# Key and value rows gathered by an adding transfer onto two copies of the edge product, with the weighing on VectorE and the picking masks on ScalarE

## The edit

A buffer of units takes the place of the gathered rows and of the sums. ScalarE copies the edge product from PSUM twice, side by side, into a unit pair (`lay`); the indirect transfer then adds the key and value rows onto it in SBUF (`compute_op=ALU.add`), so the addition on VectorE goes. A pair overlaps that of five steps before: its value part lies where the earlier step's keys were. The copy and the product run four steps ahead of the dot products. The masks that pick queries move from GpSimd to ScalarE, in two activations, and the weighing of the values from ScalarE (four activations) to VectorE (a small copy and one product).

```diff
     CH, QUAD = 8, 4
     PACE = 2
     LAG = BATCH + 8 * PACE
-    NV, NG, NE, R = LAG + 4, 6, 6, 4
+    NG, AHEAD, NE, R = 5, 4, 6, 4
+    CHAIN = (LAG + AHEAD) // NG + 2
...
-        kv = ph.sb("kv", [P, NG, 2 * D])
-        kvj = ph.sb("kvj", [P, 2 + NV, H, HV])
+        units = ph.sb("units", [P, NG, CHAIN + 1, D])
         vals = ph.sb("vals", [P, R, VALS])
         mask = ph.sb("mask", [P, R, P])
         apart = ph.sb("apart", [P, 2, P])
+        spots_apart = ph.sb("spots_apart", [P, QUAD * P])
...
+        def place(i):
+            return i % NG, CHAIN - 1 - i // NG % CHAIN
+
+        def keys(i):
+            chain, at = place(i)
+            return units[:, chain, at, :].rearrange("p (h c) -> p h c", h=H)
+
+        def values(i):
+            chain, at = place(i)
+            return units[:, chain, at + 1, :].rearrange("p (h c) -> p h c", h=H)
+
+        def keys_and_values(i):
+            chain, at = place(i)
+            return units[:, chain, at:at + 2, :]
 
...
-                def pick_rows(c):
-
-                    e.wait_ge(spots_got[c // 2 % 2], 16 * (c // 4 + 1))
-                    if c >= 2:
-                        e.wait_ge(q_done, (c - 1) * QUAD)
-                    e.tensor_scalar(pick[:, c % 2, :], spots[:, c // 2 % 2, c % 2 * QUAD * P:(c % 2 + 1) * QUAD * P],
-                                    k["own"][:, 0:1], None, ALU.is_equal).then_inc(picked, 1)
-
-                e.memset(kvj[:], 1.0).then_inc(ones_set, 1)
                 for i in range(T):
-                    u = i % NG
-                    if i % QUAD == 2:
-                        pick_rows(i // QUAD)
-                    if i >= NG:
-                        e.wait_ge(kvj_done, i - NG + 1)
-                    e.indirect_dma_start(out=kv[:, u, :], out_offset=None,
-                                         **rows_of(kv_rows, k["src"][:, i:i + 1])).then_inc(kv_got[u], 16)
-                e.wait_ge(ones_set, 1)
+                    e.wait_ge(laid, i + 1)
+                    e.indirect_dma_start(out=keys_and_values(i).rearrange("p t d -> p (t d)"), out_offset=None,
+                                         compute_op=ALU.add,
+                                         **rows_of(kv_rows, k["src"][:, i:i + 1])).then_inc(kv_got[i % NG], 16)
 
...
                     if i >= 2:
-                        e.wait_ge(kvj_done, i - 1)
+                        e.wait_ge(laid, i - 1)
...
-                edge_product(0)
+                for i in range(AHEAD):
+                    edge_product(i)
                 query(0)
                 for i in range(END):
+                    if i + AHEAD < T:
+                        edge_product(i + AHEAD)
                     if i + 1 < T:
-                        edge_product(i + 1)
                         query(i + 1)
...
                 def logits(i):
                     j, r = i // BATCH, i % BATCH + 1
                     e.wait_ge(kv_got[i % NG], 16 * (i // NG + 1))
-                    e.wait_ge(e_done, i + 1)
-                    if i >= 2:
-                        e.wait_ge(dots_done, i - 1)
-                    if i >= NV:
-                        e.wait_ge(weighed, i - NV + 1)
-                    ka, va = i % 2, 2 + i % NV
-                    by_head_kv = "p t (h c) -> p t h c"
-                    e.tensor_tensor(kvj[:, ka:va + 1:va - ka, :, 0:C],
-                                    kv[:, i % NG, :].rearrange("p (t d) -> p t d", t=2).rearrange(by_head_kv, h=H),
-                                    pe_e[i % 2][:, 0:D].unsqueeze(1).to_broadcast([P, 2, D]).rearrange(by_head_kv, h=H),
-                                    ALU.add).then_inc(kvj_done, 1)
-                    e.wait_ge(kvj_done, i + 1)
                     e.wait_ge(q_done, i + 1)
                     if j >= 2:
                         e.wait_ge(flat_done, j - 1)
                     for h in range(H):
-                        hs = slice(h * C, h * C + C)
-                        dot = e.tensor_tensor_reduce(kvj[:, ka, h, 0:C], kvj[:, ka, h, 0:C], pe_q[i % 2][:, hs], 1.0, 0.0,
-                                                     ALU.mult, ALU.add, logit[:, j % 2, h, r:r + 1])
+                        dot = e.tensor_tensor_reduce(keys(i)[:, h, :], keys(i)[:, h, :], pe_q[i % 2][:, h * C:(h + 1) * C],
+                                                     1.0, 0.0, ALU.mult, ALU.add, logit[:, j % 2, h, r:r + 1])
                     dot.then_inc(dots_done, 1)
 
...
+                def weigh(n):
+                    b, r = n // BATCH, n % BATCH + 1
+                    weight = ex[:, b % 2, :, r]
+                    by_node = vals[:, n % R, :].rearrange("p (h c) -> p h c", h=H)
+                    e.wait_ge(ex_done, b + 1)
+                    if n >= R:
+                        e.wait_ge(summed, n - R + 1)
+                    e.tensor_copy(by_node[:, :, C], weight)
+                    e.tensor_tensor(by_node[:, :, 0:C], values(n), weight.unsqueeze(2).to_broadcast([P, H, C]),
+                                    ALU.mult).then_inc(weighed, 1)
+
...
                         drop_less_one(i - LAG)
+                        weigh(i - LAG)
 
             @block.scalar
             def _(e):
-                for i in range(END):
-                    j, step = step_at(i)
+                def lay(i):
+
+                    e.wait_ge(e_done, i + 1)
+                    if i >= NG:
+                        e.wait_ge(dots_done, i - NG + 1)
+                    if i >= NG * (CHAIN - 1):
+                        e.wait_ge(weighed, i - NG * (CHAIN - 1) + 1)
+                    e.activation(keys_and_values(i), pe_e[i % 2][:, 0:D].unsqueeze(1).to_broadcast([P, 2, D]),
+                                 ACT.Copy).then_inc(laid, 1)
+
+                def pick_rows(c):
+
+                    e.wait_ge(spots_got[c // 2 % 2], 16 * (c // 4 + 1))
+                    if c:
+                        e.wait_ge(picked, c)
+                    e.activation(spots_apart[:], spots[:, c // 2 % 2, c % 2 * QUAD * P:(c % 2 + 1) * QUAD * P], ACT.Square,
+                                 bias=k["own"][:, 0:1], scale=-1.0).then_inc(spots_done, 1)
+                    e.wait_ge(spots_done, c + 1)
+                    if c >= 2:
+                        e.wait_ge(q_done, (c - 1) * QUAD)
+                    e.activation(pick[:, c % 2, :], spots_apart[:], ACT.Relu, bias=k["one"][:, 0:1],
+                                 scale=-1.0).then_inc(picked, 1)
+
+                def make_mask(n):
+                    if n >= 2:
+                        e.wait_ge(masked, n - 1)
+                    e.activation(apart[:, n % 2, :], k["iota"][:], ACT.Square, bias=k["local"][:, n:n + 1],
+                                 scale=-1.0).then_inc(apart_done, 1)
+                    e.wait_ge(apart_done, n + 1)
+                    if n >= R:
+                        e.wait_ge(summed, n - R + 1)
+                    e.activation(mask[:, n % R, :], apart[:, n % 2, :], ACT.Relu, bias=k["one"][:, 0:1],
+                                 scale=-1.0).then_inc(masked, 1)
+
+                def softmax(j, step):
...
-                    n = i - LAG
-                    if 0 <= n < T:
-                        b, r = n // BATCH, n % BATCH + 1
-                        if n >= 2:
-                            e.wait_ge(masked, n - 1)
-                        e.activation(apart[:, n % 2, :], k["iota"][:], ACT.Square, bias=k["local"][:, n:n + 1],
-                                     scale=-1.0).then_inc(apart_done, 1)
-                        e.wait_ge(apart_done, n + 1)
-                        if n >= R:
-                            e.wait_ge(summed, n - R + 1)
-                        e.activation(mask[:, n % R, :], apart[:, n % 2, :], ACT.Relu, bias=k["one"][:, 0:1],
-                                     scale=-1.0).then_inc(masked, 1)
-                        e.wait_ge(ex_done, b + 1)
-                        for h in range(H):
-                            by_weight = e.activation(vals[:, n % R, h * HV:(h + 1) * HV], kvj[:, 2 + n % NV, h, :], ACT.Copy,
-                                                     scale=ex[:, b % 2, h, r:r + 1])
-                        by_weight.then_inc(weighed, 1)
+
+                lay(0)
+                lay(1)
+                pick_rows(0)
+                for i in range(2, AHEAD):
+                    lay(i)
+                for i in range(END):
+                    if i + AHEAD < T:
+                        lay(i + AHEAD)
+                    if i % QUAD == 1 and i // QUAD + 1 < T // QUAD:
+                        pick_rows(i // QUAD + 1)
+                    j, step = step_at(i)
+                    if j is not None:
+                        softmax(j, step)
+                    if 0 <= i - LAG < T:
+                        make_mask(i - LAG)
```

(12 more changed lines are left out.)

## The computation

```python
def _tconv(x, src, dst, edge_attr, Wq, bq, Wk, bk, Wv, bv, We, Ws, bs):
    n = x.shape[0]                                # 6250, H = 4 heads of C = 64
    q = (x @ Wq + bq).reshape(n, H, C)
    k = (x @ Wk + bk).reshape(n, H, C)
    v = (x @ Wv + bv).reshape(n, H, C)
    e = (edge_attr @ We).reshape(-1, H, C)        # 194 attributes per edge
    kj = k[src] + e
    vj = v[src] + e
    logits = jnp.einsum('ehc,ehc->eh', q[dst], kj) / np.sqrt(C)
    m = jax.lax.stop_gradient(jax.ops.segment_max(logits, dst, num_segments=n))
    ex = jnp.exp(logits - m[dst])
    denom = jax.ops.segment_sum(ex, dst, num_segments=n)
    a = ex / (denom[dst] + 1e-16)
    agg = jax.ops.segment_sum(vj * a[:, :, None], dst, num_segments=n)
    return agg.reshape(n, H * C) + x @ Ws + bs
...
h = jax.nn.relu(_tconv(x, src, dst, edge_attr, Wq1, ...))
return _tconv(h, src, dst, edge_attr, Wq2, ...)
```

## Baseline

| quantity | before |
|---|---|
| median of 3 runs | 5481.44 us (5479.96 to 5486.07) |
| profiled execution | 5480.99 us, span 5479.2 us |
| PE busy | 4413.7 us (81%) |
| VectorE (DVE) busy | 4198.9 us (77%) |
| ScalarE (ACT) busy | 2981.6 us (54%) |
| GpSimd (POOL) busy | 3148.7 us (57%) |
| DMA, mean rate | 170 GB/s |

### Its profile

The page is one execution under the profiler, slowest core; times in us unless marked ns, Lnnn a source line. Parts: engine busy times, 40 slices in busy tenths (PEclk is TensorE's granted clock), DMA queues, the critical chain, the costliest instruction groups (busy, mean ns, idle before and its releaser), DMA issues. The chain is left out here.

```text
span 5479.2 us, 107747 instructions
## 1 busy us (share of the span) xinstructions
PE 4413.7 (81%) x17898; PEld 3261.8 (60%) x17898; DVE 4198.9 (77%) x21714; ACT 2981.6 (54%) x10810; POOL 3148.7 (57%) x3046
## 2 busy tenths in 40 slices
PE   3665655557979999999999997889999999999981
PEld 1333333334557777777777774567777777777760
DVE  4444444445878888888889985789898888889977
ACT  0000000001327888788888886058887888878882
POOL 5666666662066666666666661266666666666640
PEclk8777677778999999999999997999999999999985
DMA  2333333334566676666667672676666666666744
GB/s 65 102 103 102 102 101 102 102 102 130 168 200 199 201 205 204 197 203 204 202 200 205 198 206 88 187 214 202 199 207 199 202 201 205 204 200 203 205 131 141
DMA packets 590058, 930.04 MB, mean 170 GB/s; under 512 B 95970, under 2 KB 415464, under 8 KB 589397
## 3 DMA queue, kind: packets, MB, share of 16 engines
q0 software_dynamic: 173760, 546.82, 34.6%
q1 hardware_dynamic: 415638, 376.34, 22.8%
HBM read 851.46 MB, written 71.34 MB: 168 GB/s over the span
## 5 line engine op out<-in xcount | busy, mean ns | idle before, releaser
L1108 POOL DMA_INDIRECT e_kv<-kv,src x1664 | 1620.6, 974 | 813.4 <-DVE e_kvj L1213 372.1
L1354 ACT ACTIVATE e_vals<-e_kvj,e_ex 128x65 f32<-128x65 f32 x6656 | 1762.8, 336 | 0.0
L1213 DVE TENSOR_TENSOR e_kvj<-e_kv,e_e 128x512 f32<-128x512 f32 x1664 | 1124.7, 676 | 196.5 <-issue 127.9
L1169 PE MATMUL e_sum<-e_vals,e_mask 128*128 128x260 f32 x3328 | 1077.2, 406 | 219.4 <-ACT e_vals L1354 141.6
L1223 DVE CUSTOM_DVE_ANT_0 e_kvj<-e_kvj,e_q 128x64 f32<-128x64 f32 x6656 | 1075.7, 218 | 80.7 <-PE e_q L1130 11.6
L1120 PE MATMUL e_e<-e_we,e_ea 112*128 112x256 f32 x3328 | 1013.7, 385 | 80.3 <-DVE e_kvj L1213 43.6
L466 PE MATMUL e_sum<-e_x,e_mask 128*128 128x256 f32 x1664 | 661.4, 526 | 506.4 <-DVE e_mask L477 178.8
L454 POOL DMA_INDIRECT e_x<-x_rows,src x832 | 789.4, 949 | 437.1 <-issue 183.9
L1130 PE MATMUL e_q<-q,e_pick 128*128 x3328 | 1004.8, 383 | 39.2 <-POOL e_pick L1098 34.3
L1121 PE MATMUL e_e<-e_we,e_ea 112*128 112x256 f32 x3328 | 990.3, 379 | 0.0
L1098 POOL TENSOR_SCALAR e_pick<-e_spots,own 128x512 f32<-128x512 bf16 x416 | 658.4, 1583 | 422.6 <-DMA e_spots<-locals 412.5
(11 more groups left out here) (201 smaller groups left out, 3122.9 us busy)
## 6 DMA issues: line engine op xcount, KB each, us to landing
e_ea<-attr_tiles SPq DMA_DIRECT2D x1664, 112.0 KB
e_spots<-locals SPq DMA_DIRECT2D x208, 256.0 KB
e_kv<-kv,src POOLq DMA_INDIRECT x1664
kv<-n_proj_rows SPq DMA_DIRECT2D x98, 256.0 KB
e_x<-x_rows,src POOLq DMA_INDIRECT x832
n_x<-x_rows SPq DMA_DIRECT2D x98, 128.0 KB
e_block_cols<-cols SPq DMA_DIRECT2D x98, 128.0 KB
skip<-e_block_rows SPq DMA_DIRECT2D x98, 128.0 KB
```

Source lines behind the costliest of these rows:

```text
L1108: e.indirect_dma_start(out=kv[:, u, :], out_offset=None, **rows_of(kv_rows, k["src"][:, i:i + 1])).then_inc(kv_got[u], 16)
L1169: e.matmul(sums[n % 2][:, 0:VALS], mask[:, n % R, :], vals[:, n % R, :], start=True, stop=True).then_inc(summed, 1)
L1213: e.tensor_tensor(kvj[:, ka:va + 1:va - ka, :, 0:C], kv[:, i % NG, :].rearrange("p (t d) -> p t d", t=2).rearrange(by_head_kv, h=H), pe_e[ ...
L1354: by_weight = e.activation(vals[:, n % R, h * HV:(h + 1) * HV], kvj[:, 2 + n % NV, h, :], ACT.Copy, scale=ex[:, b % 2, h, r:r + 1])
```

## Timing with the edit

Run time went up by 4.0%.

The changed kernel is slower: 5698.72 us (5678.34 to 5714.16, 8 runs) against 5478.1 us (5472.28 to 5486.07, 8 runs), a ratio of 1.0402, 95% interval 1.0384 to 1.042. The span of the profiled execution went from 5479.2 to 5708.0 us.

A forecast was written before the change was run, and what follows sets the result against it. The prediction took DMA transfer as the bound: 2.18 us a step, not kept full, makes about 2.31 instead of 2.12. That is 0.19 us more in 1664 steps, some 320 us, giving 5800 us, range 5260 to 6120.

The forecast's parts named there:

- VectorE drops to 1.7 to 1.8 us a step, ScalarE stays under 2.1, GpSimd is relieved of the picks.: Second attention pass: VectorE falls from 1.90 us a step, ScalarE was at 1.72, and the picks leave GpSimd.
- The transfer takes 1.8 times as long, because its destination must be read too.: Gathers' queue, second pass: 0.90 us of DMA a step grows 1.8 times, from reading 256 KB more a step.
- The queues do not stay full, so 2.18 us of transfer make a step of 2.31 us.: Second pass, all DMA queues: the step grows 0.19 us from 2.12, over 1664 steps some 320 us.
- By the engines alone the step falls to TensorE's 1.96 us.: Second pass, DMA left aside: TensorE's busy time sets the step, 1.96 us against 2.12.
- The other side of the forecast: Second read hides, DMA under 2 us a step, TensorE sets about 2.0 us: 5280 us; faster had chance 0.36.

## Review

### Why the direction was right and the loss smaller than forecast

**Main cause.** The change is slower because its gather adds onto SBUF: in a steady stretch of the second pass the adding transfer took 1.61 us of the 16 DMA engines a step where the plain one took 0.90, the engines went from 69% to 98% busy, and the step from 2.12 to 2.28 us. With the transfer alone made plain again (the edge product is then left out of keys and values), the changed kernel ran at 0.995 of the kernel before instead of 1.040. With the destination masks made two steps earlier in both, the adding transfer ran at 1.022 and the plain one at 0.962, on the same chip: the flag alone costs 6% there. With the adding transfer alone put into the kernel before, that one ran at 1.048 (1.046 to 1.050).

The adding transfer has two prices, load on the DMA engines and a longer issue on GpSimd (1.56 us instead of 0.97). In the kernel before with the adding transfer the two cannot be told apart: DMA was at 98%, and GpSimd, which there still made the picks, waited for others for only 38 us of 1200. In the changed kernel GpSimd had room, 394 us of 1400 spent waiting for ScalarE. Taking 112 KB of other loads a step off the DMA engines removed the loss there (0.993) with the same gathers and the same issue, which points to the engines' total load. TensorE's waits for attributes, which that edit ends too, do not make it up: with eight attribute buffers these waits were gone as well, and the kernel still ran at 1.032.

**Second cause, of nearly the size of the gain that it hid.** ScalarE makes a step's destination mask behind the copy of four steps ahead, which by the code waits for TensorE's product, and behind the query masks; TensorE waits for the mask in turn. With the plain transfer this held the step at 2.14 us; making the masks two steps earlier gave 2.03 us and 0.962 of the kernel before. So the new division of work could give at most 3.8% without the adding transfer (at most, as nothing adds the edge product in that kernel), and this wait took 3.3 points of it: 0.995. In the complete changed kernel the earlier masks gave 1.022, eight attribute buffers in place of six gave 1.032, and both gave 1.015, against 1.040 with neither.

Step by step:

- *VectorE drops to 1.7 to 1.8 us a step, ScalarE stays under 2.1, GpSimd is relieved of the picks.* Right for the first two: 1.67 and 1.65 us, the double copy 0.59 us, the weighing 0.42 and its small copy 0.20. GpSimd lost the picks, but its issue of a gather rose from 0.97 to 1.56 us, which was not foreseen, and it was busy for 1.55 us a step instead of 1.37. It was still waiting for ScalarE, 1100.7 us in all.
- *The transfer takes 1.8 times as long, because its destination must be read too.* Right in size, 1.79, with luck: 1.8 was picked between 1.5 and 2 times, and no row led to it. The Trainium skill, "Collectives: The Full Stack", section "The bandwidth ceiling: the fold count and why AG ≠ RS ≠ AR", gives a reduce by DMA, in a ring of cores, about half a copy's rate for its two source reads (a ratio of 1.93). This trace agrees in direction and comes in lower, at 1.79. That the second read is the reason is not shown: no run here separates it from the larger number of smaller packets told below, and the bytes that the profile counts for a gather did not rise (0.261 MB in both).
- *The queues do not stay full, so 2.18 us of transfer make a step of 2.31 us.* This term was mis-sized: the queues stayed 98% full, and 2.21 us of transfer (1.61 + 0.60) made a step of 2.28. The forecast was a loss of 320 us; it was 221. The smaller step accounts for about 60 of these 100 us, as 0.155 us in 1664 steps is 258; most of the rest is that the stretch's step, taken for all 1664, overstates the loss of the whole kernel, whose spans differ by 229 us.
- *By the engines alone the step falls to TensorE's 1.96 us.* Wrong for the kernel as changed: with the plain transfer it stayed at 2.14. The forecast added up each engine's work and left out that the copies, the query masks and the destination masks now stand in one order on ScalarE, with TensorE waiting for the last of them. Making the masks two steps earlier brought 2.03.

The other side of the forecast, a faster kernel at 5280 us if the second read hides and TensorE then sets the step, would not have come by that alone: with the plain transfer in its place the time was 5485 us, and 5306 only with the masks moved too. The range of 5260 to 6120 us had room for both sides, and slower was given 0.58.

Open: how much of the remaining 1.5% with both edits is a full DMA, since its share read 0.98 at 189 GB/s and 0.99 at 195. Whether earlier masks would also help the kernel before, where TensorE waited for ScalarE's weighed values, was not tried. A longer lead from copy to dot products cost more (1.0705), but the DMA share fell to 0.93 and TensorE waited for late attribute loads, so the latency of copy, gather and dot products by itself was not isolated.

### What to carry to other kernels

Before handing an addition to the transfer, add up the DMA time of a step at about 1.8 times the plain gather's (measured here) beside all other queues: 0.90 + 0.55 us fitted in 2.12 us, 1.61 + 0.60 did not. Count the issue on GpSimd too, 1.56 us instead of 0.97 a gather. Work that moves to an idle engine also enters that engine's order: look at who waits for its last instruction, and try to produce that earlier, before counting the relief. A lead that is stretched for one operand shortens that of the others: here, by the code, attribute loads had two steps to spare instead of four once the product ran four steps ahead, and with the masks already earlier, eight buffers instead of six brought back 0.7 points.

### What was not expected of the hardware

- An adding gather of 128 rows of 2 KB made 144 packets (88294 / 615), a plain one 80 (52644 / 660), and a packet took the same time in both: 0.709 x 1400 x 16 / 88294 = 0.180 us and 0.426 x 1400 x 16 / 52644 = 0.181 us. The adding packet carries 1.82 KB (160.77 MB / 88294), the plain one 3.28 KB (172.55 MB / 52644).
- GpSimd's issue of an adding indirect transfer took 1.56 us, of a plain one 0.97 us, in the profile's mean. It did not get shorter when the DMA share fell to 0.90 (1555 ns).
- A DMA share of 0.98 was not the end of it. With earlier masks and more attribute buffers the same transfers ran at 195 GB/s instead of 189. With most attribute loads left out a gather's packets took 0.813 x 1200 / 559 = 1.75 us of the engines instead of 1.61, at a share of 0.90. So a packet's time is not fixed: 0.194 us there, 0.180 in the changed kernel.
